# Expert stage with its layer norm inside and shorter routing, attend products joined per tile, in an eight-stage transformer kernel

### What does this kernel compute?

```python
# L2_ffn, six times: 16 heads of 64, windows of 64 tokens that also see the window before
q = l2norm(q) * qs; k = l2norm(k) * ksc          # then rotary tables
sim  = einsum('bhwie,bhwje->bhwij', bq, bk2) * 8.0
attn = softmax(where(mask, -big, sim))
out  = einsum('bhwij,bhwje->bhwie', attn, bv2)    # the "attend" products

# L3_ffn on x = layernorm(x)
probs = softmax(x @ gate_w.T)
topk_p, topk_i = top_k(probs, 8); topk_p /= topk_p.sum(-1)
pos = place of each (token, expert) in the expert's list, tokens in order; kept if pos < 64
y   = (silu(d @ w_gate.T) * (d @ w_up.T)) @ w_down.T       # d: an expert's 64 tokens
out = sum over the token's experts of topk_p * y           # then x + out
```

### Which lines change?

The layer norm of the expert stage runs in the expert block, in the room of five weight buffers; the first four weight loads no longer wait for it, and the others wait until it has ended. Logits are computed with experts on the partitions, 512 tokens at a time, and turned back. The weights of the chosen experts are made on POOL, their sum is that of the top 8. The codes are read from PSUM without a copy. The two lists, each sorted downwards, are merged by one elementwise maximum of one list with the other reversed (the 64 largest, in no order). In the local layers the attend products of both halves of a tile follow each other after the second half's scores; the value buffers of the first half become three.

```diff
-def stage_layernorm(nc, k, src, dest=None, beside=None):
+def stage_layernorm(nc, k, src, dest=None, beside=None, within=None, room=None):
...
-        with nc.Block() as block:
+        with (nullcontext(within) if within else nc.Block()) as block:
...
+VB = (3, 2)
...
-                VA = [sa(f"locva{y}_{layer}", [P, NH, HD]) for y in range(2)]
-                VE = [sa(f"locve{y}_{layer}", [P, NH, HD]) for y in range(2)]
+                VA = [[sa(f"locva{i}{y}_{layer}", [P, 8, HD]) for y in range(VB[i])] for i in range(2)]
+                VE = [[sa(f"locve{i}{y}_{layer}", [P, 8, HD]) for y in range(VB[i])] for i in range(2)]
...
                             scores(u)
-                            if u >= 2:
+                            if i and n:
+                                attend(u - 3)
                                 attend(u - 2)
...
-                            if n >= 2:
-                                act.wait_ge(s.attended, HALVES * layer + 2 * (n - 2) + i + 1)
+                            if n >= VB[i]:
+                                act.wait_ge(s.attended, HALVES * layer + 2 * (n - VB[i]) + i + 1)
...
-                            if u >= 3:
-                                out(u - 3)
+                            if u >= 4:
+                                out(u - 4)
...
         with nc.Block() as block:
+            stage_layernorm(nc, k, k.X, within=block, room=FIVE)
...
-                for e in range(WB - 7):
+                for e in range(4):
+                    load(e)
+                sp.wait_ge(k.ln.xn, normed + NG)
+                for e in range(4, WB - 7):
                     load(e)
...
+                def expert_logits(g):
+                    pe.wait_ge(k.ln.xn, normed + g + 1)
+                    for c in range(KD):
+                        mm = pe.matmul(PS[0:NE, 4 + g, :], k.gate[:, c, :], k.XN[:, c, g * G:(g + 1) * G],
+                                       start=c == 0, stop=c == KD - 1)
+                    mm.then_inc(s.expert_logits, 1)
+
+                def turn_logits(g):
+                    pe.wait_ge(s.expert_rows, g + 1)
+                    for t in range(TG):
+                        n = g % 2 * TG + t
+                        mm = pe.transpose(PS[:, g // 2, n * NE:(n + 1) * NE], TURNED[:, g, t * P:(t + 1) * P], k.ident[0:NE, 0:NE])
+                    if g % 2:
+                        mm.then_inc(s.logits, 1)
...
-                for n in range(NT):
-                    for c in range(KD):
-                        mm = pe.matmul(PS[:, n // 8, n % 8 * NE:(n % 8 + 1) * NE], k.XN[:, c, n * P:(n + 1) * P], k.gate[:, c, :],
-                                       start=c == 0, stop=c == KD - 1)
-                    if n % 8 == 7:
-                        mm.then_inc(s.logits, 1)
+                for g in range(NG):
+                    expert_logits(g)
+                    if g:
+                        turn_logits(g - 1)
+                turn_logits(NG - 1)
...
+                def copy_logits(g):
+                    act.wait_ge(s.expert_logits, g + 1)
+                    act.activation(TURNED[:, g, :], PS[0:NE, 4 + g, :], ACT.Copy).then_inc(s.expert_rows, 1)
...
-                pool.memset(SORTED[:, :], 0.0).then_inc(s.cleared, 1)
+                weights, chosen = XT[:, :, D:ROWW], tiles(REP)
+                pool.wait_ge(s.replaced, 1)
+                pool.tensor_scalar(weights, chosen, 0.0, None, ALU.is_lt).then_inc(s.pool_steps, 1)
+                pool.wait_ge(s.pool_steps, 1)
+                pool.tensor_tensor(weights, weights, tiles(E), ALU.mult).then_inc(s.pool_steps, 1)
+                pool.wait_ge(s.inverse, 1)
+                pool.wait_ge(s.pool_steps, 2)
+                pool.tensor_tensor(weights, weights, TS[:, :].unsqueeze(2).to_broadcast([P, NT, NE]), ALU.mult).then_inc(s.weighted, 1)
...
-                step(dve.scalar_tensor_tensor(out=E, in0=REP, scalar=0.0, in1=E, op0=ALU.is_lt, op1=ALU.mult))
+                step(dve.tensor_reduce(TS[:, :], TOP[:, :, :], AX.X, ALU.add))
                 done()
-                step(dve.tensor_reduce(TS[:, :], tiles(E), AX.X, ALU.add))
-                done()
-                step(dve.reciprocal(TS[:, :], TS[:, :]))
-                done()
-                dve.tensor_tensor(XT[:, :, D:ROWW], tiles(E), TS[:, :].unsqueeze(2).to_broadcast([P, NT, NE]), ALU.mult).then_inc(s.weighted, 1)
+                dve.reciprocal(TS[:, :], TS[:, :]).then_inc(s.inverse, 1)
...
-                step(dve.tensor_copy(REP, PS[:, 6:8, :].rearrange("p a n -> p (a n)")))
-                done()
-                held = (REP, V1)
+                held = (PS[:, 6:8, :].rearrange("p a n -> p (a n)"), V1, CODE)
...
-                step(dve.tensor_copy(LIST[0:CAP, CAP:2 * CAP], PS[0:CAP, 0, 0:CAP]))
-                done()
-                dve.wait_ge(s.cleared, 1)
-                dve.sem_inc(s.carries_wait, 1)
-                held = (LIST[0:CAP, :], MERGE[1][:, :], MERGE[0][:, :])
-                for r in range(8):
-                    now, then = (held[0] if r == 0 else held[1 + r % 2]), held[1 + (r + 1) % 2]
-                    step(dve.max(SORTED[0:CAP, 8 * r:8 * r + 8], now))
-                    done()
-                    if r < 7:
-                        step(dve.match_replace(then, SORTED[0:CAP, 8 * r:8 * r + 8], now, -1.0))
-                        done()
-                dve.tensor_copy(SORTED[0:CAP, CAP:2 * CAP], SORTED[0:CAP, 0:CAP]).then_inc(s.sorted, 1)
+                for x in range(2):
+                    op = dve.tensor_tensor(SORTED[:, x * CAP:(x + 1) * CAP], LIST[0:CAP, :], PS[0:CAP, 0, 0:CAP][:, ::-1], ALU.max)
+                op.then_inc(s.sorted, 1)
```

More of the change, by code:

```diff
@@ L1 @@
-from contextlib import ExitStack
+from contextlib import ExitStack, nullcontext
 import numpy as np
@@ L124, in stage_layernorm @@
         sb, _ = pool_of(nc, ctx)
[L125 to L128, removed]
+        if room is None:
+            room = sb(f"lnroom{k.uid()}", [P, 6 * T])
+        XS, RS = (room[:, i * T:(i + 1) * T].rearrange("p (g n) -> p g n", g=NG) for i in (0, 5))
+        XC, SQ = (room[:, i * T:(i + 2) * T].rearrange("p (g c n) -> p g c n", g=NG, c=KD) for i in (1, 3))
         def cols(x, g):
@@ L1610, in stage_local_transformer @@
     ))
-    s.own_rows, s.next_rows = ([[sem(f"loc_{n}{i}{y}") for y in range(2)] for i in range(2)] for n in ("own_rows", "next_rows"))
+    s.own_rows, s.next_rows = ([[sem(f"loc_{n}{i}{y}") for y in range(VB[i])] for i in range(2)] for n in ("own_rows", "next_rows"))
     OT = k.BIG[:, :].rearrange("p (c t) -> p c t", c=CH)
@@ L1698, in probs_turn, with own_count, next_count @@
                     return 4 * HALVES * layer + (4 * u + 6 if u < HALVES - 2 else 2 * HALVES + 2 * u) + x
[L1700 to L1704, removed]
+                def own_count(n, i):
+                    y = n % VB[i]
+                    return 16 * (len(range(y, TILES, VB[i])) * layer + n // VB[i])
+                def next_count(n, i):
+                    y = n % VB[i]
+                    return 16 * (len(range(y, TILES - 1, VB[i])) * layer + n // VB[i])
                 def heads(x):
@@ L1715, in _ @@
                             for i in range(2):
-                                hs = slice(8 * i, 8 * i + 8)
+                                y, z = n % VB[i], (n + 1) % VB[i]
                                 sp.wait_ge(s.values, HALVES * layer + 2 * n + i + 1)
-                                sp.dma_start(VE[n % 2][WIN:P, hs, :], VA[n % 2][0:WIN, hs, :]).then_inc(s.own_rows[i][n % 2], 16)
+                                sp.dma_start(VE[i][y][WIN:P, :, :], VA[i][y][0:WIN, :, :]).then_inc(s.own_rows[i][y], 16)
                                 if n < TILES - 1:
-                                    if n:
-                                        sp.wait_ge(s.attended, HALVES * layer + 2 * (n - 1) + i + 1)
-                                    sp.dma_start(VE[1 - n % 2][0:WIN, hs, :], VA[n % 2][WIN:P, hs, :]).then_inc(s.next_rows[i][n % 2], 16)
+                                    if n + 1 >= VB[i]:
+                                        sp.wait_ge(s.attended, HALVES * layer + 2 * (n + 1 - VB[i]) + i + 1)
+                                    sp.dma_start(VE[i][z][0:WIN, :, :], VA[i][y][WIN:P, :, :]).then_inc(s.next_rows[i][y], 16)
                     @block.tensor
@@ L1785, in attend @@
                                 pe.wait_ge(s.out, HALVES * layer + u - 1)
-                            pe.wait_ge(s.own_rows[i][n % 2], own_count(n) + 16)
+                            pe.wait_ge(s.own_rows[i][n % VB[i]], own_count(n, i) + 16)
                             if n:
-                                pe.wait_ge(s.next_rows[i][1 - n % 2], next_count(n - 1) + 16)
+                                pe.wait_ge(s.next_rows[i][(n - 1) % VB[i]], next_count(n - 1, i) + 16)
                             for t in range(4):
-                                for w, v in ((0, VE[n % 2]), (1, VA[n % 2])):
```

(67 more changed lines are left out.)

### What does the profiler show before the change?

One profiled execution on the slowest core, in us unless ns is written; L12 is line 12 of the kernel. 1 busy time (PEld: TensorE's weight loads), 2 busy tenths in 40 slices (PEclk: granted clock), 3 DMA queues, 4 the chain that ended last, 5 costly groups with the idle time before them and its releaser, 6 DMA issues. The chain is left out here.

```text
span 4079.8 us, 67139 instructions
## 1 busy us (share of the span) xinstructions
PE 3751.6 (92%) x26121; PEld 2061.4 (51%) x26121; DVE 2312.2 (57%) x3250; ACT 2060.4 (51%) x3708; POOL 1679.5 (41%) x1620
## 2 busy tenths in 40 slices
PE   8769976889999999999999999999999999999854
PEld 5433333556644665446654566446654466545522
DVE  5664556568723876248842687228862488434542
ACT  4545544557732775337733577327753377433422
POOL 1420322167711775137730577117751377300035
PEclk9989988999999999999999999999999999999878
DMA  1012000111110110101120111101111011100298
GB/s 66 1 45 89 0 1 11 51 52 30 31 64 16 27 32 21 64 23 30 30 76 0 31 31 32 65 13 29 30 23 64 20 30 31 35 21 11 67 292 255
DMA packets 97225, 187.73 MB, mean 46 GB/s; under 512 B 14104, under 2 KB 48656, under 8 KB 95888
## 3 DMA queue, kind: packets, MB, share of 16 engines
q1 hardware_dynamic: 88704, 171.38, 13.9%
q0 software_dynamic: 6144, 9.44, 1.1%
q10 hardware_dynamic: 2064, 2.62, 0.2%
HBM read 112.45 MB, written 22.19 MB: 33 GB/s over the span
## 5 line engine op out<-in xcount | busy, mean ns | idle before, releaser
L1739 PE MATMUL PS<-locw,X 128*128 128x512 f32 x2304 | 1056.2, 595 | 19.1 <-DVE locm L1964 10.2
L2027 POOL TENSOR_TENSOR locm<-locm 128x512 f32<-128x512 f32 x384 | 489.4, 1274 | 504.8 <-DVE locm L1964 504.4
L1739 PEld LDWEIGHTS PS<-locw,X 128*128 128x128 f32 x2304 | 408.4, 190 | 415.6 <-issue 339.8
L2037 POOL TENSOR_TENSOR locm<-locm,locrn 128x512 f32<-128x512 f32 x384 | 393.1, 1045 | 366.8 <-ACT locrn L1861 366.8
L1962 DVE TENSOR_TENSOR locm<-PS,loctab 128x512 f32<-128x512 f32 x384 | 265.4, 691 | 325.7 <-ACT locsq L1851 325.2
L2044 POOL TENSOR_TENSOR locpr<-locpr,locrs 128x512 f32<-128x512 f32 x384 | 391.7, 1041 | 130.0 <-DVE locrs L1991 114.0
L2152 PE MATMUL PS<-locxn,locw 128*128 128x512 f32 x960 | 417.2, 593 | 0.0
L1895 ACT ACTIVATE locva<-PS 128x512 f32<-128x512 f32 x192 | 115.1, 600 | 429.5 <-issue 389.9
L2152 PEld LDWEIGHTS PS<-locxn,locw 128*128 128x128 f32 x960 | 181.4, 190 | 233.0 <-issue 231.3
L2281 DVE SCALAR_TENSOR_TENSOR loch<-PS,locvec,locgl 128x512 f32<-128x512 f32 x144 | 107.9, 749 | 325.4 <-PE PS L2152 260.0
L1964 DVE TENSOR_TENSOR locm<-PS,loctab 128x512 f32<-128x512 f32 x384 | 261.0, 680 | 0.0
(11 more groups left out here) (334 smaller groups left out, 6386.2 us busy)
## 6 DMA issues: line engine op xcount, KB each, us to landing
locve<-locva SPq DMA_DIRECT2D x372, 128.0 KB, 2.3
locw<-in_L2f_wqkv SPq DMA_DIRECT2D x36, 512.0 KB, 9.6
BIG<-in_L3f_gu SPq DMA_DIRECT2D x16, 768.0 KB, 5.9
moe_sums<-none SPq DMA_DIRECT2D x2, 4352.0 KB, 18.7
locw<-in_L2f_w SPq DMA_DIRECT2D x6, 1386.0 KB
BIG<-moe_sums SPq DMA_DIRECT2D x16, 512.0 KB, 9.6
moewp<-in_L3f_gu SPq DMA_DIRECT2D x10, 768.0 KB, 6.8
loctab<-in_L2f_tabs SPq DMA_DIRECT2D x6, 1024.0 KB, 12.4
```

The costliest lines, as they stand in the source:

```text
L1739: mm = pe.matmul(PS[:, o % 2, :], k.X[:, j, at - j:at - j + P], W[:, j, col:col + G], start=j == 0, stop=j == KD - 1)
L2027: pool.tensor_tensor(M1[:, j, :], M1[:, j, :], M2[:, x, :], ALU.add).then_inc(s.paired, 1)
L2037: pool.tensor_tensor(heads(M1[:, j, :]), heads(M1[:, j, :]), RN[:, i, x, :].unsqueeze(2).to_broadcast([P, 8, HD]), ALU.mult).then_inc(s.re ...
```

### How fast was the old version?

| | before |
|---|---|
| runs (us) | 4077.72, 4087.66, 4095.62; median 4087.66 |
| profiled execution (us) | 4081.63, span 4079.8 |
| busy share of the span | PE 92%, DVE 57%, ACT 51%, POOL 41% |
| mean granted TensorE clock | 0.968 of full speed |
| DMA | 187.73 MB, mean 46 GB/s |
| six local layers | most of the 40 slices between the fifth and the thirty-sixth |
| layer norm and expert stage | about 3839 to 4080 us |

### Did it help?

The edit hardly moved the run time (-0.42%).

| | before | after |
|---|---|---|
| median of 7 runs (us) | 4083.76 | 4066.58 |
| ratio, 95% interval | | 0.9958, 0.994 to 0.9976 |
| profiled execution (us), span | 4081.63, 4079.8 | 4064.33, 4062.4 |
| six local layers (us) | 2869.26 | 2859.98 |
| expert stage, from its layer norm's first sum to the end (us) | 240.6 | 233.0 |

The kernel became 0.4% faster. Single runs of one kernel spread by some 20 us. In the profiles of this study stages that the change leaves alone vary by about that much: the local stage began between 823.5 and 840.6 us, and the stage between it and the expert stage took 139.0 to 145.9 us. So the parts are read as lengths of stages within one trace.

The account below looks back on a forecast made before the run. The prediction took DMA to bound the expert stage and TensorE the local stage; 13 us from the expert stage plus 7 us from the local layers made 20 us, from 4087.66 to 4068 us, range 4048 to 4084.

Parts of the forecast that it names:

- DMA bounds the expert stage, so early transfers count more than the shorter chain: Expert stage: DMA share 0.95 at 308 GB/s, so early transfer starts count; four weight pairs, 15 us, move beside the layer norm.
- The routing gets about 20 us shorter: Expert stage: first gather about 20 us earlier; router products 13.89 us to about 4 us of tail, merge 8.1 to about 1.
- At least 9 us of it reach the end, and I take 13: Expert stage: gain at the end between 9 and 20 us, taken as 13 us.
- The floor: Expert stage: least gain, 9 us, as the token store waits for three POOL steps, about 6.5 us, with DMA full afterwards.
- ceiling: Expert stage: largest gain, 20 us, the time by which the first gather can start earlier.
- The local layers gain 7 us by one entry into the attend products less per tile: Local layers, TensorE: one entry wait of about 0.2 us saved on 90 of 96 tiles, taken as 0.08 us each, 7 us.
- a deduction: Local layers, TensorE: the direct step from scores to transposes costs part of the saved entry wait, leaving 0.08 us per tile.
- The rival: Local layers: uneven halves make TensorE wait 1.1 us on each of 90 tiles, costing 99 us, 4167 us; slower given 0.09.

### Why the total came out as predicted, and its two terms did not

The main cause of the measured outcome: the kernel went from 4083.76 to 4066.58 us (ratio 0.9958, 0.994 to 0.9976) by two gains of about the same size. With the attend products joined, the six local layers took 2859.98 us where they had taken 2869.26, 9.3 us less. With early weight loads and a shorter routing together, the expert stage took 233.0 us where it had taken 240.6, 7.6 us less. In the two traces the stages that the change leaves alone add up to another 0.5 us. The prediction gave 4068 us, 20 us below a median of 4087.66; it put 13 us down to the expert stage and 7 us to the local layers. The sum held, the split did not. That the sum came so close is luck in part: one term was 5.4 us too large and the other 2.3 us too small, and the median of seven runs before the change lies 3.9 us below that of the three runs from which the prediction started.

- **DMA bounds the expert stage, so early transfers count more than the shorter chain: right, but only half of it.** With the shorter routing alone, its loads held behind the layer norm, the stage took 243.4 us, no less than the 240.6 before, though its first gather came 15.6 us sooner. The token store (the write of the token rows to DRAM, from which the gathers read) was issued 6.5 us earlier there, but beside the loads it took 22.4 us and landed 7.3 us later. With the early loads alone the stage took 241.7 us, since the queues then stood nearly idle for 15 us (share 0.13) until the token store. The early loads fill the time beside the layer norm, and the short routing brings the token store soon enough behind them. The gain needs both.
- **The routing gets about 20 us shorter: nearly right.** From the layer norm's first sum to the first gather it was 57.5 us, before 75.5: 18.0 us less. The merge of the lists went from 8.1 to 0.91 us as forecast; the logits ended 5.7 us behind the layer norm, not 4. TensorE itself is the limit there: from the first wide product, which starts 3.6 us before the layer norm ends, to the last turning back it is busy for 8.51 of 8.80 us.
- **At least 9 us of it reach the end, and I take 13: mis-sized.** The floor was reckoned from the token store, which was to come 9 us earlier. It came 6.4 us earlier, counted from the layer norm (issued at 3864.90 after 3829.38, before at 3881.08 after 3839.20): the three POOL steps took 2.79, 2.36 and 1.90 us, 7.05 instead of 6.5, and the logits 1.7 us more, which is most of the difference. The expert stage then gained 7.6 us; with the expert part put in alone it gained 12.2 us, on the same code, and why the two differ is open. So this term is known only as 7.6 to 12.2 us, and 13 lay above both. Both lie between the lead of the token store (6.4 us) and that of the first gather (18.0 us), as the prediction's floor and ceiling had it.
- **Where the other 10 us went: into the loop.** Its transfers are the same as before, but the loop now starts while more of the weights are still to come: POOL waited 36.1 us for earlier scatters, before 23.1, and on the chain that ended last scatters took 96.1 us, before 71.5. With the weight loads of the last 18 pairs cut to a sliver the two kernels differ by 17.7 us at the end (222.2 and 204.5 us, one execution each), most of the 20.1 us by which the first gather leads there, and scatters take 15.0 and 15.1 us of the chain. So the loss comes with the weight loads in the loop, shown by taking them away, and the chain shows it in scatters that take longer beside them: 9.0 us each after and 7.1 us before, on average over the nine that ran beside loads, and 3.7 to 3.9 us without. With the expert part alone 5.7 us were lost instead of 10, so the size varies from trace to trace. The Trainium skill, in "DMA: Bandwidth & Descriptors", section "Issuing engines are not separate DMA queues", says that transfers started by different engines run on the same 16 DMA engines and interleave; the trace agrees, with a share of 1.05 in the loop and 0.58 without the loads.
- **The local layers gain 7 us by one entry into the attend products less per tile: right that the joining saves TensorE's time, but too small, and a deduction did not occur.** A tile of the steady stage went from 18.34 to 18.19 us, 0.15 us and not 0.08; 90 joined tiles make 13.5 us, of which 9.3 arrived (4 us went to TensorE's clock, below). The prediction had counted the wait of 0.2 us at the entry, taken off part of it for the direct step from scores to transposes, and left out the way out of the products. The timeline of TensorE after shows that the direct step costs no more than the step into the attend products:

```profile
2013.12 1.10 PE L1779 MATMUL PS<-lockt,locqt 64*64 64x128 f32 x32
2014.16 1.09 PE L1753 MATMUL PS<-ident,locm 128*128 128x128 f32 x8
```

From the start of the scores to what follows it is 1.04 us here, and 1.04 us as well where the attend products follow, in the first two of the lines below. What is saved is the slower first step and the way out:

```profile
2003.02 1.10 PE L1779 MATMUL PS<-lockt,locqt 64*64 64x128 f32 x32
2004.06 0.34 PE L1796 MATMUL PS<-locpt,locve 128*64 128x64 f32 x4
2004.22 0.29 PE L1796 MATMUL PS<-locpt,locva 128*64 128x64 f32 x4
2004.34 0.29 PE L1796 MATMUL PS<-locpt,locve 128*64 128x64 f32 x4
...
2005.86 0.29 PE L1796 MATMUL PS<-locpt,locva 128*64 128x64 f32 x4
2006.07 1.09 PE L1753 MATMUL PS<-ident,locm 128*128 128x128 f32 x8
```

Groups of attend products start 0.12 us apart, the second one 0.16 after the first, and the transposes 0.21 after the last: 0.04 and 0.09 us over the usual step. They are spent once per tile less, which is nearly all of the 0.15 us. The Trainium skill, in "TensorEngine Tiling (Array Packing)", section "Key Properties", says that a change of the tiling mode drains TensorE. The trace agrees where 128*64 gives way to 128*128 (0.21 against 0.12 us). The change away from the 64*64 scores takes the same 1.04 us from their start whichever shape follows, so a cost of it is not shown.
- **The rival, that uneven halves make TensorE wait about an attend on each of 90 tiles and the kernel ends at 4167 us: did not occur.** With three value buffers for the first half and two for the second, TensorE was busy 18.19 of 18.19 us in a tile, although ScalarE waited up to 3.2 us at the value copy.

### What carries over to other kernels?

Where a stage is bound by DMA, a shorter chain of compute is worth only what it lets transfers start and land earlier, and a transfer moved into an idle stretch is worth only what keeps the queues full behind it; look for the hole that the move leaves. Both can be nothing alone (241.7 and 243.4 us beside 240.6) and something together (228 to 233 us). In a stage where TensorE is full, put products of one tile shape next to each other: each run of them has a way in and a way out, here 0.13 of the 0.15 us that a tile gained.

### What did the runs show of the hardware?

The 4 us that are missing in the local layers are TensorE's clock. From a layer's first table load to that of its FFN the first layer went from 364.56 to 362.28 us, the second and the fifth from 362.26 to 360.04, but the other three only from 362.24 or 362.25 to 361.35 to 361.43. The last five layers differ in their first eight projections, here of the second and the third layer from TensorE's timeline after:

```profile
1301.41 3.67 PE L1743 MATMUL PS<-locw,X 128*128 128x512 f32 x8 [1.76 <-PEq L2097]
...
1777.01 5.37 PE L1743 MATMUL PS<-locw,X 128*128 128x512 f32 x8 [1.76 <-PEq L2097]
```

and as stretches, with the granted clock as the third number from the end:

```profile
1301.40:1306.00 4.60, 3.91 (x9) 1.66 (x10) 3.00 (x6) 3.47 (x4) 0.22 (x1) 1.00 0.64 199
1777.00:1782.70 5.70, 5.37 (x8) 2.02 (x8) 2.74 (x5) 3.17 (x4) 0.00 (x0) 0.70 0.57 186
```

Ahead of both TensorE had stood idle for the same 1.76 us; in one the clock stayed at 2.4 GHz, in the other much of the stretch ran at 1.2 GHz (a mean of 0.70). The eight projections took 1.70 us longer, and the layer ended about 1.35 us later. This came in three of the last five layers of each of the four kernels with joined attend products, not always the same three, and in none of the last five of the four kernels without (362.24 to 362.26 us each). The first layer begins at 1.2 GHz in the kernel before as in the one after (a clock of 0.50 over its first 4 us), behind more than 14 us in which TensorE stood idle. Why the clock falls behind 1.76 us in these layers is not settled.
